# Expert stage of a graph layer: order of the scatters moved from GpSimd to SyncE, gathers issued five tiles ahead

**Profile.** How to read it: one execution, slowest core, us unless ns; L and a number is a source line. 1 busy time by engine, 2 the same in 40 slices (tenths; PEclk the granted TensorE clock), 3 DMA queues, 4 the chain that set the end, 5 groups by cost and what they waited for, 6 DMA issues and landing times. The chain is left out here.

```text
span 1226.2 us, 26602 instructions
## 1 busy us (share of the span) xinstructions
PE 1093.1 (89%) x7190; PEld 840.7 (69%) x7191; DVE 902.7 (74%) x1987; ACT 814.5 (66%) x2874; POOL 814.4 (66%) x875
## 2 busy tenths in 40 slices
PE   4999956899999999999999999998993799999992
PEld 3677744567667667766676666767982788888872
DVE  5688557999999999999999999977886522332320
ACT  3344400588888898888888898834773656666661
POOL 4676657777777777777777777507871456666662
PEclk9999965799999999999999999999995899999996
DMA  8333448888888888888888888676227533443344
GB/s 239 114 126 120 144 116 251 240 242 240 241 240 238 245 236 238 242 244 238 240 243 237 240 235 244 196 238 216 87 82 227 152 61 62 65 62 63 64 64 122
DMA packets 130429, 220.53 MB, mean 180 GB/s; under 512 B 24773, under 2 KB 89453, under 8 KB 129993
## 3 DMA queue, kind: packets, MB, share of 16 engines
q0 software_dynamic: 48832, 138.49, 41.8%
q1 hardware_dynamic: 81480, 80.63, 21.5%
HBM read 188.00 MB, written 34.25 MB: 181 GB/s over the span
## 5 line engine op out<-in xcount | busy, mean ns | idle before, releaser
L661 POOL DMA_INDIRECT KV<-kv,ixs x464 | 476.6, 1027 | 150.1 <-issue 115.8
L677 ACT ACTIVATE KV<-KV,WS 128x65 f32<-128x65 f32 x1728 | 434.0, 336 | 18.0 <-ACT RR L723 14.8
L790 PE MATMUL ps_o<-KV,PM 128*128 128x260 f32 x928 | 253.6, 396 | 21.2 <-DVE PM L909 14.9
L771 PE MATMUL ps_qe<-Q,PT 128*128 x1392 | 202.2, 285 | 5.6 <-DVE PT L877 4.8
L790 PEld LDWEIGHTS ps_o<-KV,PM 128*128 128x128 f32 x928 | 159.3, 191 | 61.2 <-DVE PM L909 30.2
L771 PEld LDWEIGHTS ps_qe<-Q,PT 128*128 128x128 bf16 x1392 | 137.3, 100 | 53.1 <-issue 9.9
L795 PE MATMUL ps_o<-ACC,ident 128*128 x464 | 157.8, 422 | 0.6 <-ACT ACC L703 0.6
L898 DVE TENSOR_TENSOR KV<-KV,ps_qe 128x512 f32<-128x512 f32 x232 | 149.7, 676 | 0.2
L891 DVE TENSOR_TENSOR KV<-KV,ps_u 128x1024 f32<-128x1024 f32 x116 | 140.2, 1209 | 8.5 <-DMA KV<-kv,ixs 8.5
L1560 POOL DMA_INDIRECT acc<-YG,DX x56 | 89.2, 1592 | 78.4 <-issue 46.6
L904 DVE TENSOR_REDUCE S<-KV 128x16 f32<-128x1024 f32 x116 | 138.8, 1197 | 1.1
(11 more groups left out here) (293 smaller groups left out, 1635.8 us busy)
## 6 DMA issues: line engine op xcount, KB each, us to landing
dlb<-dl_rows SPq DMA_DIRECT2D x116, 128.0 KB
tyb<-ty_rows SPq DMA_DIRECT2D x116, 64.0 KB
KV<-kv,ixs POOLq DMA_INDIRECT x464
kv<-kvb SPq DMA_DIRECT2D x25, 258.0 KB, 2.6
xs_rows<-xs SPq DMA_DIRECT2D x25, 256.0 KB, 2.7
KV<-xs_rows SPq DMA_DIRECT2D x10, 640.0 KB, 9.7
Q<-in_f_W_dram SPq DMA_DIRECT2D x8, 512.0 KB, 6.8
KV<-in_f_W_dram SPq DMA_DIRECT2D x8, 512.0 KB, 6.3
```

The costliest lines, as they stand in the source:

```text
L661: pool.indirect_dma_start(kv[:, c % KR, n, :], None, d["kv"], bass.IndirectOffsetOnAxis(ap=T["ixs"][:, c % KR, n:n + 1], axis=0)).then_inc ...
L677: m = a.activation(part, part, ACT.Copy, scale=W[:, c % 2, s * H + h:s * H + h + 1])
L771: m = pe.matmul(T["ps_qe"][:, p % 3, k, :], T["PT"][:, h, (p % 2 * 2 + k) * P:(p % 2 * 2 + k + 1) * P], T["Q3"][:, bass.ds(at + n * C, C)] ...
L790: m = pe.matmul(T["ps_o"][:, p % RO, 0:A], PM[:, p // 2 % 2, p % 2 * 2 + k, :], kv[:, c % KR, 2 * x + k, C:KVW], start=(k == 0), stop=False)
```

**Timings so far.**

| what | value |
|---|---|
| median of 3 runs | 1226.24 us |
| profiled execution, its own time | 1227.94 us |
| its span in the profile | 1226.2 us |
| expert stage, first gather to end of span | 965.3 to 1226.2 us |
| PE busy in the span | 1093.1 us (89%) |
| POOL busy in the span | 814.4 us (66%) |
| gathers of the expert stage, L1543 POOL | x56, median 992 ns, 2.8 us to landing |
| scatters, L1560 POOL | x56, median 1594 ns, 3.8 us to landing |
| PE idle for gathered rows, 965 to 1205 us | 17.0 us in 20 waits, the first of them 5.4 us |

**Computes.**

```python
def _L0_ffn_ref(x, gate_w, gate_b, W1, b1, W2, b2):
    xf = x.reshape(-1, Dd)
    probs = jax.nn.softmax(xf @ gate_w + gate_b, axis=-1)
    top2_vals, top2_idx = jax.lax.top_k(probs, 2)
    cw = jnp.zeros((N, Ee)).at[jnp.arange(N)[:, None], top2_idx].add(top2_vals)
    def step(acc, params):
        w1, bb1, w2, bb2, we = params
        h = jax.nn.gelu(xf @ w1 + bb1, approximate=False)
        y = h @ w2 + bb2
        return (acc + we[:, None] * y, None)
    ...
xn = _layernorm(x)
x = x + gnn(xn, edges) + mix(xn)
x = x + _L0_ffn_ref(_layernorm(x), ...)
```

**Modification.** The waits that keep the order of the scatters, and the register loads of `turn_i`, move to SyncE, which signals the new semaphore `s_or` once per tile; GpSimd waits for that one. One more gather is issued ahead of the loop, so each tile's turn issues the gather five tiles ahead (and ScalarE copies its indices accordingly) into the same four buffers. The first group is still written out with a full wait for the previous scatter; the last two groups are written out, and their scatters now take their waits from `turn_i` too.

```diff
+    def follows(j, u, n):
+        return not isinstance(j, int) or UE * j + u + n < NTILE
...
-        with eng.Fori(1, NI - 1, 1) as j:
+        with eng.Fori(1, NI - 2, 1) as j:
             for u in range(UE):
-                body(j, u, True)
-        for u in range(UE):
-            body(NI - 1, u, False)
+                body(j, u)
+        for j in (NI - 2, NI - 1):
+            for u in range(UE):
+                body(j, u)
...
         @block.sync
         def _(sp):
+            turns = []
+            def order(j, u):
+                if u == 0 and (not isinstance(j, int) or j > 0):
+                    turns[:] = nc.values_load_multi_w_load_instructions(
+                        T["turn_i"][0:1, bass.ds(UE * j, UE)], engines=(mybir.EngineType.SP,), min_val=16, max_val=16 * NI)[1]
+                wait(sp, s_sc[(u - 2) % UE], (j + 1 if u >= 2 else j) * 16)
+                if not isinstance(j, int) or j > 0:
+                    sp.wait_ge(s_sc[(u - 1) % UE], turns[u])
+                elif u:
+                    sp.wait_ge(s_sc[u - 1], 16)
+                sp.nop(nofuse=True).then_inc(s_or, 1)
+            each_group_of_tiles(sp, order)
...
-            def scatter(j, u, more):
-                if more:
-                    gather(j + 1, u)
+            def scatter(j, u):
+                if follows(j, u, UE + 1):
+                    gather(j + 1 + (u + 1) // UE, (u + 1) % UE)
                 pool.wait_ge(s_di, UE * j + u + 1)
                 pool.wait_ge(s_ye, UE * j + u + 1)
-                wait(pool, s_sc[(u - 2) % UE], (j + 1 if u >= 2 else j) * 16)
-                if not isinstance(j, int):
-                    if u == 0:
-                        turns[:] = nc.values_load_multi_w_load_instructions(
-                            T["turn_i"][0:1, bass.ds(UE * j, UE)], engines=(mybir.EngineType.Pool,), min_val=16, max_val=16 * NI)[1]
-                    pool.wait_ge(s_sc[(u - 1) % UE], turns[u])
-                elif UE * j + u:
-                    pool.wait_ge(s_sc[(u - 1) % UE], (j + 1 if u else j) * 16)
+                pool.wait_ge(s_or, UE * j + u + 1)
                 pool.nop(nofuse=True)
...
             for u in range(UE):
                 gather(0, u)
+            gather(1, 0)
             each_group_of_tiles(pool, scatter)
...
-            def tile(j, u, more):
+            def tile(j, u):
                 g = UE * j + u
-                if more:
-                    gather_indices(j + 1, u)
+                if follows(j, u, UE + 1):
+                    gather_indices(j + 1 + (u + 1) // UE, (u + 1) % UE)
...
             weights(0, 1)
+            gather_indices(1, 0)
             activate(0, 0)
```

More of the change, by code:

```diff
@@ L1502, in phase_experts @@
     s_sc = [sem(f"ex_scattered{u}") for u in range(UE)]
-    s_gi, s_di, s_t, s_xt, s_wc, s_h, s_hg, s_y, s_yb, s_ye, s_out = (sem("ex_" + n) for n in
+    s_gi, s_di, s_t, s_xt, s_wc, s_h, s_hg, s_y, s_yb, s_ye, s_out, s_or = (sem("ex_" + n) for n in
         ("gather_indices", "scatter_indices", "turned", "turned_copied", "weights_copied", "hidden", "activated", "rows", "rows_biased", "rows_weighted",
-         "rows_out"))
+         "rows_out", "scatter_order"))
     NI = NTILE // UE
@@ L1512, in offset @@
         return load_values(nc, engine, T["off"][0:1, n, bass.ds(g, 1)], high)[0]
+    def follows(j, u, n):
+        return not isinstance(j, int) or UE * j + u + n < NTILE
     def each_group_of_tiles(eng, body):
         for u in range(UE):
-            body(0, u, True)
-        with eng.Fori(1, NI - 1, 1) as j:
+            body(0, u)
+        with eng.Fori(1, NI - 2, 1) as j:
             for u in range(UE):
-                body(j, u, True)
-        for u in range(UE):
-            body(NI - 1, u, False)
+                body(j, u)
+        for j in (NI - 2, NI - 1):
+            for u in range(UE):
+                body(j, u)
     with nc.Block() as block:
@@ L1535, in _ @@
         def _(pool):
-            turns = []
             def gather(j, u):
@@ L1589, in activate @@
                     a.activation(HT[:, u % 2, m, :], T["ps_h"][:, m, 0:SLOTS], ACT.Gelu, bias=WB[:, u % 2, 2 * HID + m:2 * HID + m + 1]).then_inc(s_hg, 1)
-            def tile(j, u, more):
+            def tile(j, u):
                 g = UE * j + u
-                if more:
-                    gather_indices(j + 1, u)
+                if follows(j, u, UE + 1):
+                    gather_indices(j + 1 + (u + 1) // UE, (u + 1) % UE)
                 wait(a, s_sc[u], j * 16 * HB)
                 a.copy(T["DX"][:, u, :], T["DI"][:, bass.ds(g * HB, HB)]).then_inc(s_di, 1)
-                if more or u + 1 < UE:
+                if follows(j, u, 1):
                     activate(j + (u + 1) // UE, (u + 1) % UE)
-                if more or u + 2 < UE:
+                if follows(j, u, 2):
                     weights(j + (u + 2) // UE, (u + 2) % UE)
```

**Estimate beforehand.** TensorE was taken as nearly the bound, 56 tiles of 3.84 us from 973.3 us; last scatter at 1188.0 + 3.8 to the output's copy + 12.5 to the end = 1204.3 us, with half a microsecond for stalls: 1205 us, range 1201.5 to 1212.

**Outcome.** Faster: a run takes 1.6% less time than it did.

| | before | changed |
|---|---|---|
| median | 1226.41 us (1226.23 to 1227.67) | 1207.14 us (1206.51 to 1207.40) |
| ratio, 95% interval | | 0.9841 [0.9827, 0.9856] |
| profiled execution, its own time | 1227.94 us | 1207.40 us |
| span in the profile | 1226.2 us | 1205.2 us |
| TensorE, transposes in tile 0 to those in tile 53 | 973.31 to 1193.87 = 220.56 us | 972.47 to 1177.01 = 204.54 us |

"Tile 0" is the tile of TensorE's loop whose transposes are the third pair, the one at 973.31 us before. The span fell by 21.0 us: 16.02 between tiles 0 and 53, 4.89 behind them, 0.84 because the stage began sooner, less 0.75 given back behind the last scatter (0.04 less up to the output's copy, 0.79 more from there). The change touches neither of these last two.

What follows compares the result with a forecast made beforehand.

Steps and rivals of the forecast that it cites:

- TensorE is nearly the bound: Expert stage: the chain of waits has a tile every 3.84 us where nothing is late; only late gathers lose time.
- GpSimd stands 2.50 us ahead of the first scatter of a group: Loop of the expert stage: register loads delay the next gather, and TensorE then waits 0.48 us for its rows.
- any such lateness: Gathers landing late in the loop, first group and expert changes; issuing one tile, 3.84 us, earlier was to exceed it.
- The last values would be ready at about 1187.4 us: End of the expert stage: TensorE ends at about 1186.3 us, plus a microsecond for two VectorE operations; 17 us sooner.
- the estimated 0.6: Last scatter: it was to follow its values by about 0.6 us, where before it started 5.7 us after them.
- that tail: Behind the last values: the last scatter, no longer held by its predecessors, was to save 5 us more.
- From the copy of the output to the end of the span 12.5 us: End of the kernel: this stretch was to stay at 12.5 us, as before the change.
- The sum of 1204.3 us: Whole kernel: 1188.0 + 3.8 + 12.5 = 1204.3 us, 22 us less.
- the half microsecond that the forecast left for stalls: Expert stage: half a microsecond left for a stall or two around the first, still serial, group.
- the hop over SyncE: Scatter order: if SyncE reached each tile late, about 5 us a tile, 56 tiles would end at about 1270 us; given little.

**Why the prediction was right, and which part of the change did it.**

The prediction was 1205 us, between 1201.5 and 1212 us; the changed kernel takes 1207.14 us against 1226.41 us (ratio 0.9841, interval 0.9827 to 0.9856). **The main cause is the lead: a gather issued one tile sooner.** With nothing but that added to the kernel before, the time fell from 1225.13 to 1212.16 us, and the 53 tiles from TensorE's third pair of transposes to its last went from 220.56 to 204.67 us (a pair of transposes turns the gathered rows of one tile; "tiles" below are these 53). Letting the last four scatters follow their data brought the rest: without it the changed kernel took 1213.36 us, 6.2 us more. The order kept by SyncE brought nothing that can be seen beside the two others: with it put back on GpSimd the kernel took 1207.16 us and the 53 tiles 204.54 us, as in the changed kernel.

Point by point:

- *TensorE is nearly the bound, at 3.84 us a tile, and loses only what late gathers cost.* Right. The 53 tiles take 204.54 us, 3.86 us each, and TensorE is busy for all of the 163 us from 1021 to 1184 us. Before, it waited for gathered rows 18 times behind its start, 11.1 us in all; the changed kernel does so only at its start.
- *In the loop the gather goes out late because GpSimd stands 2.50 us ahead of the first scatter of a group, for the register loads.* Right in kind, too large in size. Part of those 2.50 us is the wait for the tile's values: the first scatter of a group started 2.3 us after its values, the one ahead of it, which has no loads, 0.8 us after its own, so the four loads cost about 1.5 us. Under four tiles of lead that was enough: TensorE waited 0.42 to 0.50 us behind seven of the loop's twelve groups. The three largest waits (1.35 to 1.73 us) had a second part that the prediction does not have: their gathers took 3.61 to 3.74 us to land instead of 2.8, so 0.8 to 0.9 us of each was a slow landing.
- *The change takes loads and order off GpSimd, and a gather is issued a tile earlier, more than any such lateness.* The second half carried the result alone; the first half, named beside it as if both were needed, is the step that the runs corrected. The longest wait for a gather was 1.73 us, and the lead adds 3.85 us. With the loads still on GpSimd (2.49 us of idle time there) the rows landed 3.3 us ahead of their transposes. Taking only the lead back, with SyncE keeping the order, cost 4.6 us and left four waits, of 0.19 to 1.86 us: two around the serial first group, one at a change of expert, and one (0.86 us) whose gather took 4.41 us to land. So what is left without the lead is a weaker remedy for the same lateness: the stall that came once a group is gone, and so are most of those at a change of expert, but not those of the serial first group and not all slow landings. The two remedies overlap, and their gains must not be added.
- *The last values would be ready at about 1187.4 us and the last scatter start at 1188.0 us.* They were ready at 1187.34 us and it started at 1188.21 us, 0.87 us behind them instead of the estimated 0.6. Part of the agreement is luck: the stage began 0.84 us sooner in this execution, which made up for tiles of 3.86 us instead of 3.84, 1.0 us over the 53.
- *The last tiles belong to one expert, so the last scatter follows its values, and that tail is worth 5 us.* The last two scatters start 1.86 us apart, so neither waits for the other's landing (3.8 us). The tail is worth 4.9 us when one trace is subtracted from the other, but it was worth 6.2 us to the changed kernel. With TensorE faster and the last group still serial, scatters 4.6 us apart or more meet tiles that come every 3.7 us, and the queue is longer: in the changed kernel with the last group made serial the last scatter started 6.99 us after its values, and in the kernel before with the lead alone 7.15 us, where it was 5.70 us before. The prediction's sum took the tail in its right place, from the values on, so the total did not suffer.
- *From the copy of the output to the end of the span 12.5 us.* It was 13.25 us. The sum of 1204.3 us was also a span, and the time of an execution lies above it: 1207.40 us against a span of 1205.2 us. These two, 0.8 and 2.2 us, are more than the 2.1 us between forecast and median; the half microsecond that the forecast left for stalls was not needed.
- *The strongest way to a slower kernel is the hop over SyncE, about 5 us a tile.* It did not happen. In the first group, where every scatter waits for the one before, they start 4.65 us apart (mean of four) with SyncE between them and were 4.75 us apart without it, and the other kernels measured, with SyncE and without, lie between these two. In the loop, within one expert, scatters start 0.77 us after their values, as the fourth scatter of a group did before (0.76 us), so SyncE's signal is not what they wait for.

A scatter is busy on GpSimd for 1.59 us and lands 3.8 us after its start. The Trainium skill, page "Perfetto Trace Analysis", section "DMA Instruction — SWDGE (GPSIMD)", says that the window shown for such an instruction ends when the descriptors are written, not when the data has moved; by that rule an order that must hold in DRAM is paid in landings, and the traces agree: in the kernel before and the changed one 4.5 to 4.8 us from start to start wherever one scatter waits for another, against 1.86 us for the last two in the changed kernel. The page "DMA: Bandwidth & Descriptors" of the Trainium skill, section "Anatomy of one DMA — SWDGE (gpsimd) path", puts about 2 us of every such transfer down to its fixed part, mostly the receipt of the write; here 2.2 us lie between the end of the scatter's busy time and its landing, the moving of the data included.

The clock's share is small: in the kernel before, TensorE waited 1.73 us, then the granted clock was 0.66 from 1000 to 1005 us, and one tile took 5.60 us instead of 3.85. The Trainium skill, page "TensorE: Matmul & The Clock Gate", section "HAM oscillation — how this bites in real kernels", describes waits for DMA between bursts of matmuls after which the clock falls; the kernel before shows one such fall, the changed kernel none from 990 to 1184 us. At the start of the stage, around TensorE's first wait of 5.4 and 5.5 us, both show a lower clock (0.67 and 0.76 from 970 to 975 us).

What stays open: SyncE's order alone, with four tiles of lead and a serial last group, was not run; what is known is the changed kernel with the lead taken back, whose 53 tiles took 209.94 us against 220.56 us before, with the last scatters freed as well. Nor was it traced why some gathers take 3.6 us and more to land.

**What to carry to other kernels.**

When an in-order queue both fetches ahead and waits for results, look at how late its fetches are (here 1.7 us at most) and at what one more stage of lead gives (3.85 us). Where the buffers' release allows it, as here, the lead makes the queue's other delays and the slow landings harmless; moving the delays to another engine then brought nothing more. Two remedies for one wait don't add up; run each alone before keeping both. And a serial tail must be priced on the faster kernel: here it was worth 4.9 us by subtraction and 6.2 us once the tiles came faster.

**What the runs showed of the hardware.**

- Handing a wait through a second engine cost no time that shows: with SyncE waiting for the landing and signalling GpSimd, serial scatters start 4.65, 4.73 and 4.74 us apart in the first group of three kernels; with GpSimd waiting itself, 4.75, 4.71 and 4.65 us in the three others.
- A gather of 128 rows landed 2.8 us after its start in the median, but now and then took 3.6 to 4.0 us, and once 4.41 us; the three largest waits of the kernel before fell on such gathers.
- Four register loads in front of a scatter cost GpSimd about 1.5 us: it started 2.30 us after its values with them and 0.77 us without.
- A wait of 1.73 us on TensorE was followed by a lower granted clock (0.66 over the next 5 us), and one of 1.86 us at the same place in another kernel was not (1.00).
